# Masks as sixteen 32x32 products, an extra load for their turned copies, and a later start of the adapter loads

## Chip, cores and metric

The kernel runs on all 8 NeuronCores of one Trainium2 chip. Each core computes 512 of the 4096 tokens (2 batches of 2048), and the cores exchange nothing. The metric is the device time in microseconds of the slowest core.

## What is computed

A gated cross-attention block and a mixture of linear adapters, both with a layer norm ahead and a residual. Cut to what matters:

```
xn   = layernorm(x)                      # 2 x 2048 x 512
q    = xn @ Wq ; k, v = context @ Wkv    # 16 heads of 32, 128 context rows
s    = where(mask, -inf, q k^T / sqrt(32))
p    = exp(s - max) / (sum + exp(-max))  # softmax with one padding logit of 0
x    = x + tanh(g0) * (p v @ Wproj + bproj)
W    = sum_k weights[k] * ffn_W[ids[k]]  # 8 adapters of 512 x 512, float32, out of 32
x    = x + tanh(g1) * (layernorm(x) @ W^T + sum_k weights[k] * ffn_b[ids[k]])
```

The mask is a boolean for each token and each of the 128 context rows, the same for all heads.

## The kernel before, in words

Each engine has its own program, written out in order by hand in `flamingo_program`; semaphores join them. Nothing is reordered by a planner: what stands behind a waiting instruction on an engine waits too.

Tokens stand along the free axis (512 columns), channels along the partitions. Queries and keys are made in four groups of four heads: a group g has its 128 channels in the partitions, 32 for each head. The scores of a group go to the PSUM tile `sc`, four banks, one for each head j, each of 128 context rows by 512 tokens. A round g of attention is then:

- TensorE adds the masks: `masks(heads)`, line 728, one product of 128x128 (a bf16 identity, `eye_bf`, by `mask_bf`, which is the mask times -1e38) for each head, which starts the accumulation in its bank. Then `scores(g)`, line 738, adds the scores on top: four heads in four 32-row tiles of the array, float32, so two products each.
- VectorE takes the maxima (`quarter_maxima`, line 466), TensorE turns them (`turn`, line 744), VectorE writes a row of them (`maxima`, lines 471 to 477), TensorE subtracts it from the scores (`subtract_maxima`, line 749, four products of 32x128).
- ScalarE takes the exponentials in two halves of two banks (`exponentials`, line 354), each of which counts `exp_ready` up. A bank is free for the masks of the next round when its half is done.

TensorE fills the time between with the queries of the next group (`queries`, line 711, three products for the high and low halves of a split float32), the keys (`keys`, line 673) and the values (`values`, line 721). Before this change `masks((0, 1))` stands behind the first half of the exponentials, then some filler, then `masks((2, 3))` behind the second half. The masks of round 0 are added early, between the transposes of x, while TensorE waits for inputs. `keep_busy` (line 815) are products of zeros at the start.

Beside the rounds, ScalarE and VectorE mix the adapters into one matrix. ScalarE's program holds `scale_adapter(0)`, `scale_adapter(3)` and `scale_adapter(5)` (line 340) between the rounds, each behind a wait for its adapter; VectorE's holds `add_adapter(1, ...)`, `(2, ...)`, `(4, ...)` (line 504) ahead of and behind the maxima of round 2. GpSimd adds adapters 5 and 6 to 3 (line 277). Behind the rounds come the projection (`project`, line 802), the second layer norm and the adapter products (`adapt`, lines 929 and 941).

The loads. SP issues, in this order and without waits, x in two parts, `first` (context, first keys' and queries' weights, 768 KB), `second` (1 MB: three groups of key weights and one of query weights), `third` (512 KB, query weights), the bias, `wproj` to `wp_sb` (1 MB), and `wv` (1 MB). ScalarE issues `small` to `consts` (148 KB), which holds the identity and the mask as bytes. GpSimd issues the eight adapters with indirect loads of 1 MB each (`load_adapter`, line 229): 0, 1, `b_rows`, 2 behind a wait for `second_in`; adapter k from 3 on behind the landing of adapter k - 3. Ahead of them GpSimd makes `mask_bf` (line 246), `eye_bf` and the inverse deviations; behind adapter 2 it scales the bias (line 263).

ScalarE's part up to round 1, which the steps below follow: `keep_q0(0)`, `high_queries` of the second weights, `keep_q0(1)`, `high_queries` of the third, `high_projection(0)` (line 380, waits for `wp_in`), `keep_q(1)`, `keep_k(1)`, the exponentials of round 0, `keep_k(2)`, `keep_k(3)`, `high_projection(1)`, `padding(0)`, `scale_adapter(0)`, `keep_q(2)` (line 336), the exponentials of round 1.

Of the kernel before, what the change touches and what calls it, by code (L numbers as in the profile page):

```python
# [7 lines left out]
F32, F32R, BF16 = mybir.dt.float32, mybir.dt.float32r, mybir.dt.bfloat16  # L8
U8, I32 = mybir.dt.uint8, mybir.dt.int32
# [4 lines left out]
P = 128  # L14
MASKED = -1e38
# [5 lines left out]

EYE, PICK, GATE, WEIGHT, IDS, ROW, WEIGHT_COL, IDS_COL, MASK, SMALL = 0, 128, 144, 146, 154, 162, 163, 164, 168, 296


def flamingo_program(nc, x, first, small, second, third, wv, wproj, bproj, ffn_w, ffn_b, out):
    TOK, C = x.shape
# [13 lines left out]
    with ctx:  # L40
        def sb(name, shape, dt):
            return ctx.enter_context(nc.sbuf_tensor(name, shape, dt))
# [6 lines left out]
        def sem(name):  # L49
            return ctx.enter_context(nc.semaphore(name))  # L50
# [42 lines left out]
        ones = sb("ones", [P, P], F32R)  # L93
        mask_bf = sb("mask_bf", [P, TOK], BF16)
        eye_bf = sb("eye_bf", [P, P], BF16)
# [22 lines left out]
        def piece(a, n):  # L118
# [10 lines left out]
        pick = consts[:, PICK:PICK + TB]  # L129
        mask_u8 = consts[:, MASK:SMALL].bitcast(U8)  # L130

# [16 lines left out]

        small_in, first_in, second_in, third_in, wv_in, wp_in = (
            sem(n) for n in ("small_in", "first_in", "second_in", "third_in", "wv_in", "wp_in"))  # L150
        x_in = [sem(f"x_in{i}") for i in range(2)]
# [40 lines left out]
        def half(i):  # L192
            return slice(i * HALF, i * HALF + HALF)

        def rows(j):
            return slice(D * j, D * j + D)
# [9 lines left out]
        @block.sync  # L206
        def _(sp):

            x_v = x.rearrange("(i p t) d -> p i t d", p=P, t=2)
            for i in range(2):  # L210
                sp.dma_start(x_sb[:, 2 * i:2 * i + 2, :], x_v[:, i, :, :]).then_inc(x_in[i], 16)
            sp.dma_start(first_sb[:], first).then_inc(first_in, 16)
            sp.dma_start(second_sb[:], second).then_inc(second_in, 16)
            sp.dma_start(third_sb[:], third).then_inc(third_in, 16)
            sp.dma_start(bias_p[:], bproj.partition_broadcast(P)).then_inc(bias_in, 16)
            sp.dma_start(wp_sb[:], wproj).then_inc(wp_in, 16)
            sp.dma_start(wv_sb[:], wv).then_inc(wv_in, 16)
            out_v = out.rearrange("(i p t) d -> p i t d", p=P, t=2)
            for n, (t, columns) in enumerate(OUT_PARTS):
                sp.wait_ge(out_ready, n + 1)  # L220
                sp.dma_start(out_v[:, t // 2, t % 2, columns], x_sb[:, t, columns]).then_inc(stored, 16)
            sp.wait_ge(stored, 16 * len(OUT_PARTS))

        @block.gpsimd
        def _(pool):
# [19 lines left out]
            pool.wait_ge(small_in, 16)  # L245
            nc.gpsimd.tensor_scalar(mask_bf[:], mask_u8, MASKED, 0.0, ALU.mult, ALU.add).then_inc(mask_ready, 1)
            nc.gpsimd.tensor_scalar(eye_bf[:], eye, 1.0, 0.0, ALU.mult, ALU.add).then_inc(eye_ready, 1)
            for t in range(T):
                invert_deviation(t)
            pool.wait_ge(index_ready, 1)  # L250
            pool.wait_ge(second_in, 16)
            load_adapter(0)
# [6 lines left out]


            pool.wait_ge(bias_in, 16)
            pool.wait_ge(tanh_ready, 1)
            nc.gpsimd.tensor_scalar(bias_p[:], bias_p[:], tanh_g[:, 0:1], 0.0, ALU.mult, ALU.add).then_inc(bias_p_ready, 1)

# [48 lines left out]
        def _(act):  # L313
# [58 lines left out]
            keep_xt(3)  # L372
            keep_q0(0)
            high_queries(second_sb[:, 3 * KB * P:4 * KB * P], (1,), second_in)
            keep_q0(1)
            high_queries(third_sb[:], (2, 3), third_in)
# [274 lines left out]
        def _(pe):  # L651
# [73 lines left out]

            def masks(heads):
                for j in heads:
                    mm(sc[:, j, :], eye_bf[:], mask_bf[:], start=True, stop=False, skip_group_check=True)  # L728

# [91 lines left out]
            transpose_x(0)  # L821
            pe.wait_ge(mask_ready, 1)
            pe.wait_ge(eye_ready, 1)
            masks((0, 1))
            transpose_x(1)
            masks((2, 3))
            pe.wait_ge(first_in, 16)
# [5 lines left out]
            queries_0(0, (1, 2))  # L833
            queries_0(1, (0, 2, 1))
            scores(0)

# [7 lines left out]
            keys(3, (0, 1))  # L844
            pe.wait_ge(exp_ready, 1)
            masks((0, 1))
            keys(3, (2, 3))
            pe.wait_ge(exp_ready, 2)
            masks((2, 3))
            scores(1)  # L850
# [7 lines left out]
            values(2, (0,))  # L858
            pe.wait_ge(exp_ready, 3)
            masks((0, 1))  # L860
            values(2, (1,))
            pe.wait_ge(exp_ready, 4)
            masks((2, 3))
            scores(2)
# [7 lines left out]
            numerators(0)  # L872
            pe.wait_ge(exp_ready, 5)
            masks((0, 1))
            pe.wait_ge(exp_ready, 6)
            masks((2, 3))
            scores(3)
# [145 lines left out]
```

## Time and profile before

| | us |
|---|---|
| median of 3 runs | 84.05 |
| lowest and highest | 84.01, 91.5 |
| the profiled execution, its own time | 84.08 |
| span of its slowest core (core 2) | 82.2 |
| spans of the eight cores | 80.6 to 82.2 |

The span runs from the first to the last instruction of a core; 1.9 us of the profiled execution lie around it. Its granted TensorE clock is full on all cores. TensorE has work in 91% of the span, VectorE in 78%, ScalarE in 48%, GpSimd in 44%; the DMA engines are full from about 2 to 48 us. All rows below are of core 2 unless a line says otherwise. In a timeline a row is a start, a busy time, engine, line, operation, output and inputs, shapes, and how many instructions are merged; the brackets hold the idle time ahead of it and what ended that. Lines are those of the kernel before.

### The profile page before, as it was taken

What the parts mean: (1) busy time and instruction counts of PE and PEld (TensorE: products, weight loads), DVE (VectorE), ACT (ScalarE), POOL (GpSimd) and SP (SyncE); (2) the same over time, 40 slices, a digit from 0 to 9 for tenths busy, and PEclk for the clock granted to TensorE, in tenths of its full rate; (3) what the DMA queues carried; (4) which work ended last, traced back from release to release, by engine and by line L of the source; (5) the groups of instructions that cost most, each with busy time, mean ns of one, the idle gap of its engine ahead of it and who ended that gap; (6) DMA issues with size and microseconds to landing.
All of it is one profiled execution on the core that took longest, in us unless ns stands there. A gap on an engine that the chain in (4) does not pass through costs nothing.

```text
span 82.2 us, 1116 instructions; the slowest of 8 cores (80.6 to 82.2 us)
## 1 busy us (share of the span) xinstructions
PE 74.5 (91%) x398; PEld 48.4 (59%) x400; DVE 64.2 (78%) x106; ACT 39.4 (48%) x55; POOL 35.9 (44%) x41
## 2 busy tenths in 40 slices
PE   2999889979998999999999699999999997999960
PEld 2777559937775586556423111488688444867850
DVE  2008995829799779997999799999879998976640
ACT  4100774760299585509766519950800955062000
POOL 2007850187500136544440696998190000399700
PEclk9999999999999999999999999999999999999999
DMA  0899999999999999979999950069900000000651
GB/s 8 205 237 301 283 291 303 313 333 379 319 319 331 322 344 303 327 291 343 279 299 295 363 203 4 0 126 193 191 0 0 0 0 0 0 8 0 255 191 64
DMA packets 3493, 16.49 MB, mean 201 GB/s; under 512 B 408, under 2 KB 792, under 8 KB 2080
## 3 DMA queue, kind: packets, MB, share of 16 engines
q0 software_dynamic: 1472, 9.45, 38.0%
q1 hardware_dynamic: 1872, 6.82, 25.9%
q10 hardware_dynamic: 144, 0.15, 0.9%
q8 instruction: 3, 0.05, 0.3%
q14 instruction: 2, 0.02, 0.1%
HBM read 14.32 MB, written 1.05 MB: 187 GB/s over the span
## 4 chain that ended last, share of the span: by engine, by line
PE 42%; DMA 21%; DVE 14%; ACT 5%; issue 5%; SPq 5%; POOL 3%; POOLq 1%; DVEq 0%
DMA wp_sb<-in_wproj 21%; PE sc L802 7%; PE b L802 6%; PE b L711 5%; PE sc L941 4%; PE b L721 4%; PE b L929 3%; POOL x_sb L297 3%; DVE adapter L504 3%; DVE quarter_max L466 3%; PE sc L738 3%; ACT probs L354 2%; PE sc L728 2%; DVE shift_row L475 2%; DVE lo L518 1%
## 5 line engine op out<-in xcount | busy, mean ns | idle before, releaser
L229 POOL DMA_INDIRECT adapter<-in_ffn_w,w_index x8 | 10.2, 1270 | 18.2 <-DMA adapter<-in_ffn_w,w_index 13.2
L466 DVE TRANSPOSE_TENSOR_REDUCE quarter_max<-sc 128x64 f32<-128x2048 f32 x4 | 9.2, 2298 | 2.0 <-PE sc L738 2.0
L277 POOL TENSOR_TENSOR adapter<-adapter 128x1024 f32<-128x1024 f32 x3 | 7.1, 2379 | 6.0 <-ACT adapter L340 3.9
L297 POOL TENSOR_TENSOR x_sb<-x_sb,bias_f 128x512 f32<-128x512 f32 x4 | 5.1, 1289 | 9.4 <-DVE lo L518 9.4
L815 PE MATMUL b<-shift_row 128*128 128x512 f32 x22 | 7.8, 532 | 1.4 <-DVE shift_row L547 1.4
L340 ACT ACTIVATE adapter<-adapter,mix 128x2048 f32<-128x2048 f32 x3 | 6.0, 2007 | 5.1 <-DMA adapter<-in_ffn_w,w_index 5.1
L815 PEld LDWEIGHTS b<-shift_row 128*128 128x128 f32 x22 | 5.9, 273 | 3.0 <-DVE shift_row L547 1.4
L354 ACT ACTIVATE probs<-sc 128x1024 f32<-128x1024 f32 x6 | 5.8, 1026 | 3.5 <-PE sc L749 3.5
L504 DVE SCALAR_TENSOR_TENSOR adapter<-adapter,mix 128x1024 f32<-128x1024 f32 x6 | 7.3, 1272 | 0.0
L447 DVE BATCH_NORM_STATS2 bn<-x_sb 128x6 f32<-128x512 f32 x4 | 2.7, 686 | 4.8 <-DMA x_sb<-in_x 4.8
L738 PE MATMUL sc<-q_sb,k_sb 32*128 32x512 f32 x32 | 4.6, 640 | 0.5 <-issue 0.5
L728 PE MATMUL sc<-mask_bf,eye_bf 128*128 128x512 bf16 x14 | 4.2, 380 | 0.6 <-ACT probs L354 0.4
L271 POOL TENSOR_TENSOR o_lo<-o_sb,o_hi 128x512 fp32r<-128x512 f32 x3 | 4.1, 1484 | 1.0 <-ACT o_hi L384 1.0
L721 PE MATMUL b<-wv_sb,first_sb 128*128 128x256 f32 x16 | 4.3, 392 | 0.0
L380 ACT CAST wp_hi<-wp_sb 128x1024 fp32r<-128x1024 f32 x2 | 2.1, 1048 | 4.0 <-DMA wp_sb<-in_wproj 4.0
L384 ACT CAST o_hi<-o_sb 128x512 fp32r<-128x512 f32 x4 | 2.5, 618 | 2.9 <-DVE o_sb L493 2.9
L941 PE MATMUL sc<-adapter,probs 128*128 128x512 f32 x8 | 3.7, 602 | 0.0
L721 PEld LDWEIGHTS b<-wv_sb,first_sb 128*128 128x128 f32 x16 | 2.9, 189 | 1.4 <-issue 1.0
L711 PE MATMUL b<-hi 128*128 128x512 f32 x12 | 3.7, 427 | 0.0
L455 DVE TENSOR_TENSOR lo<-b,hi 128x512 fp32r<-128x512 f32 x4 | 2.8, 690 | 1.1 <-ACT hi L328 1.1
L711 PE MATMUL b<-hi,lo 128*128 128x512 f32 x12 | 3.6, 407 | 0.0
L711 PE MATMUL b<-lo,hi 128*128 128x512 f32 x12 | 3.5, 398 | 0.0
(136 smaller groups left out, 178.4 us busy)
## 6 DMA issues: line engine op xcount, KB each, us to landing
x_sb<-in_x SPq DMA_DIRECT2D x2, 512.0 KB, 6.3
second_sb<-in_second SPq DMA_DIRECT2D x1, 1024.0 KB, 12.9
wp_sb<-in_wproj SPq DMA_DIRECT2D x1, 1024.0 KB, 17.4
wv_sb<-in_wv SPq DMA_DIRECT2D x1, 1024.0 KB, 22.6
adapter<-adapter POOLq DMA_DIRECT2D x2, 512.0 KB, 5.5
first_sb<-in_first SPq DMA_DIRECT2D x1, 768.0 KB, 10.1
out<-x_sb SPq DMA_DIRECT2D x3, 256.0 KB, 2.3
third_sb<-in_third SPq DMA_DIRECT2D x1, 512.0 KB, 13.8
```

The source lines that it names most:

```text
L229: nc.gpsimd.indirect_dma_start(out=adapter[k], out_offset=None, in_=ffn_w, in_offset=bass.IndirectOffsetOnAxis(ap=w_index[:, k:k + 1], axi ...
L277: nc.gpsimd.tensor_tensor(adapter[3][:, columns_of(i)], adapter[3][:, columns_of(i)], adapter[k][:, columns_of(i)], ALU.add).then_inc(pool ...
L297: nc.gpsimd.tensor_tensor(x_sb[:, t, :], x_sb[:, t, :], bias_f[:], ALU.add).then_inc(x1b_ready, 1)
L354: nc.scalar.activation(PROBS[g][:, heads, :], sc[:, heads, :], ACT.Exp, scale=SCALE).then_inc(exp_ready, 1)
L466: nc.vector.tensor_reduce(quarter_max[:, :, 0:TB], sc[:].rearrange("p h (b i) -> p h b i", i=BLOCK), AX.X, ALU.max, apply_transpose=True). ...
L504: nc.vector.scalar_tensor_tensor(out=adapter[0][:, part], in0=adapter[k][:, part], scalar=mix[:, k:k + 1], in1=adapter[0][:, part], op0=AL ...
L711: last = mm(b4[:], (WQ_LO if product == 2 else WQ_HI)[g][:, k, :], (xt_lo if product == 1 else xt_hi)[:, k, :], start=(step == 0), stop=(s ...
L721: last = mm(b7[:, half(i)], ctx_t[:, k, :], wv_sb[:, k, half(i)], start=(k == 0 and i == 0), stop=(k == KB - 1), skip_group_check=True)
L738: last = mm(sc[:, j, :], k_sb[rows(j), g, :], q_sb[rows(j), g % 2, :], start=False, stop=True, skip_group_check=True)
L802: last = mm(PROJ_BANK[t], (o_lo if product == 2 else o_hi)[:, g, tile(t)], (wp_lo if product == 1 else wp_hi)[:, g, :], start=(g == 0 and ...
L815: mm(b4[:], zeros[:, 0:P], zeros, start=True, stop=True)
L941: last = mm(FFN_BANK[0], probs[1][:, 0, k * P:k * P + P], four(adapter[0])[:, k, :], start=(k == 0), stop=(k == KB - 1))
```

## The change

The mask is no longer part of `small`: a new input `masks` (128 x 4 x 512 bytes, 256 KB) holds four copies, copy j turned by 32 j partitions. SP loads it between `first` and `second`. GpSimd converts it in two pieces to `mask_bf`, now 128 x 4 x 512 bf16. `masks(heads)` becomes `add_masks()`: for each head j four products of a 32x32 block of the identity; product r reads the partitions of quadrant r of copy j and writes quadrant q = (r + j) mod 4 of bank j. Over the four heads all sixteen pairs (r, q) occur once. It is called once a round, right ahead of `scores(g)`, behind both halves of the exponentials of the round before.

On GpSimd the bias is scaled ahead of the adapter loads, and these wait for `wp_in` in place of `second_in`. On ScalarE `keep_q0(1)` stands ahead of `high_queries` of the second weights.

```diff
@@ -19,10 +19,10 @@
 CENTRED_BY_ACT = (1, 2, 3)
 
 
-EYE, PICK, GATE, WEIGHT, IDS, ROW, WEIGHT_COL, IDS_COL, MASK, SMALL = 0, 128, 144, 146, 154, 162, 163, 164, 168, 296
-
-
-def flamingo_program(nc, x, first, small, second, third, wv, wproj, bproj, ffn_w, ffn_b, out):
+EYE, PICK, GATE, WEIGHT, IDS, ROW, WEIGHT_COL, IDS_COL, SMALL = 0, 128, 144, 146, 154, 162, 163, 164, 168
+
+
+def flamingo_program(nc, x, first, small, masks, second, third, wv, wproj, bproj, ffn_w, ffn_b, out):
     TOK, C = x.shape
     M = P
     D = C // HEADS
@@ -91,7 +91,8 @@
         inv_x = sb("inv_x", [P, GROUPS, TB], F32)
         inv_rows = sb("inv_rows", [P, TB, BLOCK], F32)
         ones = sb("ones", [P, P], F32R)
-        mask_bf = sb("mask_bf", [P, TOK], BF16)
+        mask_bf = sb("mask_bf", [P, HG, TOK], BF16)
+        mask_u8 = sb("mask_u8", [P, HG, TOK], U8)
         eye_bf = sb("eye_bf", [P, P], BF16)
         tanh_g = sb("tanh_g", [P, 2], F32)
         mix = sb("mix", [P, NK], F32)
...
@@ -192,6 +192,9 @@
         def half(i):
             return slice(i * HALF, i * HALF + HALF)
 
+        def quadrant(q):
+            return slice(BLOCK * q, BLOCK * q + BLOCK)
+
         def rows(j):
             return slice(D * j, D * j + D)
 
@@ -210,6 +213,7 @@
             for i in range(2):
                 sp.dma_start(x_sb[:, 2 * i:2 * i + 2, :], x_v[:, i, :, :]).then_inc(x_in[i], 16)
             sp.dma_start(first_sb[:], first).then_inc(first_in, 16)
+            sp.dma_start(mask_u8[:], masks).then_inc(masks_in, 16)
             sp.dma_start(second_sb[:], second).then_inc(second_in, 16)
             sp.dma_start(third_sb[:], third).then_inc(third_in, 16)
             sp.dma_start(bias_p[:], bproj.partition_broadcast(P)).then_inc(bias_in, 16)
@@ -243,12 +247,19 @@
             nc.gpsimd.memset(quarter_max[:], 0.0).then_inc(blank_ready, 1)
             pool.wait_ge(half_ready, 1)
             pool.wait_ge(small_in, 16)
-            nc.gpsimd.tensor_scalar(mask_bf[:], mask_u8, MASKED, 0.0, ALU.mult, ALU.add).then_inc(mask_ready, 1)
             nc.gpsimd.tensor_scalar(eye_bf[:], eye, 1.0, 0.0, ALU.mult, ALU.add).then_inc(eye_ready, 1)
             for t in range(T):
                 invert_deviation(t)
+            pool.wait_ge(masks_in, 16)
+            for i in range(2):
+                nc.gpsimd.tensor_scalar(mask_bf[:, 2 * i:2 * i + 2, :], mask_u8[:, 2 * i:2 * i + 2, :], MASKED, 0.0,
+                                        ALU.mult, ALU.add).then_inc(mask_ready, 1)
             pool.wait_ge(index_ready, 1)
-            pool.wait_ge(second_in, 16)
+
+            pool.wait_ge(bias_in, 16)
+            pool.wait_ge(tanh_ready, 1)
+            nc.gpsimd.tensor_scalar(bias_p[:], bias_p[:], tanh_g[:, 0:1], 0.0, ALU.mult, ALU.add).then_inc(bias_p_ready, 1)
+            pool.wait_ge(wp_in, 16)
             load_adapter(0)
             load_adapter(1)
             nc.gpsimd.indirect_dma_start(
@@ -257,10 +268,6 @@
             ).then_inc(b_in, 16)
             load_adapter(2)
 
-
-            pool.wait_ge(bias_in, 16)
-            pool.wait_ge(tanh_ready, 1)
-            nc.gpsimd.tensor_scalar(bias_p[:], bias_p[:], tanh_g[:, 0:1], 0.0, ALU.mult, ALU.add).then_inc(bias_p_ready, 1)
 
             for k in range(3, NK):
                 pool.wait_ge(w_in[k - 3], 16)
@@ -371,8 +378,8 @@
             keep_xt(2)
             keep_xt(3)
             keep_q0(0)
+            keep_q0(1)
             high_queries(second_sb[:, 3 * KB * P:4 * KB * P], (1,), second_in)
-            keep_q0(1)
             high_queries(third_sb[:], (2, 3), third_in)
 
             def high_projection(i):
@@ -723,9 +730,13 @@
                 if k == KB - 1 and 1 in halves:
                     last.then_inc(v_mm, 1)
 
-            def masks(heads):
-                for j in heads:
-                    mm(sc[:, j, :], eye_bf[:], mask_bf[:], start=True, stop=False, skip_group_check=True)
+            def add_masks():
+
+                for j in range(HG):
+                    for r in range(P // BLOCK):
+                        q = (r + j) % (P // BLOCK)
+                        mm(sc[quadrant(q), j, :], eye_bf[quadrant(r), quadrant(r)], mask_bf[quadrant(r), j, :], start=True, stop=False,
+                           skip_group_check=True)
 
             def scores(g):
                 if g == 0:
@@ -819,11 +830,7 @@
             keep_busy(WARM_UP_X)
             pe.wait_ge(small_in, 16)
             transpose_x(0)
-            pe.wait_ge(mask_ready, 1)
-            pe.wait_ge(eye_ready, 1)
-            masks((0, 1))
             transpose_x(1)
-            masks((2, 3))
             pe.wait_ge(first_in, 16)
             pe.wait_ge(zero_ready, 1)
             keys(0)
@@ -832,6 +839,9 @@
             transpose_x(3)
             queries_0(0, (1, 2))
             queries_0(1, (0, 2, 1))
+            pe.wait_ge(eye_ready, 1)
+            pe.wait_ge(mask_ready, 2)
+            add_masks()
             scores(0)
 
             queries(1, range(10))
@@ -842,11 +852,9 @@
             subtract_maxima(0)
             keys(2)
             keys(3, (0, 1))
-            pe.wait_ge(exp_ready, 1)
-            masks((0, 1))
             keys(3, (2, 3))
             pe.wait_ge(exp_ready, 2)
-            masks((2, 3))
+            add_masks()
             scores(1)
 
             queries(2, range(11))
@@ -856,11 +864,9 @@
             subtract_maxima(1)
             values(1, (0, 1))
             values(2, (0,))
-            pe.wait_ge(exp_ready, 3)
-            masks((0, 1))
             values(2, (1,))
             pe.wait_ge(exp_ready, 4)
-            masks((2, 3))
+            add_masks()
             scores(2)
 
             values(3, (0, 1))
@@ -870,10 +876,8 @@
             subtract_maxima(2)
             sums(0, ALL)
             numerators(0)
-            pe.wait_ge(exp_ready, 5)
-            masks((0, 1))
             pe.wait_ge(exp_ready, 6)
-            masks((2, 3))
+            add_masks()
             scores(3)
 
             pe.wait_ge(q_ready, GROUPS - 1)
@@ -1004,13 +1008,13 @@
     cores = []
     for c in range(CORES):
         b, rows = c // per, slice(c % per * tok, (c % per + 1) * tok)
-        own = small.copy()
 
         by_tile = mask[b, rows].reshape(2, P, 2, P).transpose(3, 0, 2, 1).reshape(P, tok)
-        own[:, MASK:SMALL] = np.ascontiguousarray(by_tile.astype(np.uint8)).view(np.float32)
+
+        turned = np.stack([np.roll(by_tile.astype(np.uint8), -D * j, axis=0) for j in range(HG)], 1)
         here = rows_over_partitions(context[b].T).reshape(P, KB * P)
         cores.append({'x': np.ascontiguousarray(x[b, rows]),
-                      'first': np.concatenate([here, group(wkv, 0), group(wq, 0)], 1), 'small': own, **shared})
+                      'first': np.concatenate([here, group(wkv, 0), group(wq, 0)], 1), 'small': small, 'masks': turned, **shared})
 
     nc = bacc.Bacc("TRN2", target_bir_lowering=False, num_devices=CORES)
     args = [nc.dram_tensor(f"in_{name}", a.shape, mybir.dt.from_np(a.dtype), kind="ExternalInput").ap()
```

## Rows read from the trace of the kernel before

**Rows 1.** The chain of waits, whole span: start us, us, what.

```profile
4.72 17.40 DMA wp_sb<-in_wproj
...
22.14 1.05 ACT wp_hi L380
...
33.39 0.43 PE sc L728 x2
```

**Rows 2.** Timeline of ScalarE: start us, us, engine, line, operation, idle before.

```profile
28.26 2.01 ACT L340 ACTIVATE adapter<-adapter,mix 128x2048 f32<-128x2048 f32 x1 [1.03 <-DMA adapter<-in_ffn_w,w_index]
...
31.95 1.94 ACT L354 ACTIVATE probs<-sc 128x1024 f32<-128x1024 f32 x2 [0.85 <-PE sc L749]
...
36.81 2.01 ACT L340 ACTIVATE adapter<-adapter,mix 128x2048 f32<-128x2048 f32 x1 [2.82 <-DMA adapter<-in_ffn_w,w_index]
38.72 0.67 ACT L403 ACTIVATE v_sb<-b,tanh_g 128x512 f32<-128x512 f32 x1
39.96 0.59 ACT L336 COPY q_sb<-b 128x512 f32<-128x512 f32 x1 [0.57 <-PE b L711]
40.47 1.94 ACT L354 ACTIVATE second_sb<-sc 128x1024 f32<-128x1024 f32 x2
```

**Rows 3.** Timeline of VectorE, 30 to 47 us.

```profile
32.48 3.67 DVE L504 SCALAR_TENSOR_TENSOR adapter<-adapter,mix 128x1024 f32<-128x1024 f32 x3
36.07 2.31 DVE L466 TRANSPOSE_TENSOR_REDUCE quarter_max<-sc 128x64 f32<-128x2048 f32 x1
...
39.91 3.63 DVE L504 SCALAR_TENSOR_TENSOR adapter<-adapter,mix 128x1024 f32<-128x1024 f32 x3
...
44.59 2.25 DVE L466 TRANSPOSE_TENSOR_REDUCE quarter_max<-sc 128x64 f32<-128x2048 f32 x1
```

**Rows 4.** Timeline of TensorE, three stretches.

```profile
17.17 1.14 PE L738 MATMUL sc<-q_sb,k_sb 32*128 32x512 f32 x8 [0.46 <-issue]
...
22.46 0.51 PE L749 MATMUL sc<-shift_row,ones 32*128 32x512 f32 x4
22.90 1.70 PE L673 MATMUL b<-first_sb,second_sb 128*128 128x128 f32 x12
...
25.73 0.60 PE L728 MATMUL sc<-mask_bf,eye_bf 128*128 128x512 bf16 x2
26.27 1.14 PE L738 MATMUL sc<-q_sb,k_sb 32*128 32x512 f32 x8
```

**Rows 5.** Timeline of GpSimd, whole span.

```profile
6.66 0.62 POOL L246 TENSOR_SCALAR mask_bf<-consts 128x512 bf16<-128x512 uint8 x1 [5.56 <-DMA consts<-in_small]
...
16.11 1.23 POOL L229 DMA_INDIRECT adapter<-in_ffn_w,w_index  x1 [4.44 <-DVE w_index L566]
...
31.60 1.78 POOL L229 DMA_INDIRECT adapter<-in_ffn_w,w_index  x1 [2.19 <-DMA adapter<-in_ffn_w,w_index]
...
52.84 1.89 POOL L287 DMA_DIRECT2D adapter<-adapter  x2
```

**Rows 6.** DMA view, 16 to 20.7 us, the only queue listed: packets, MB, share.

```profile
q1 hardware_dynamic: 256, 1.63, 99.3%
```

**Rows 7.** DMA view, 16 to 21 us, GpSimd queue.

```profile
q0 software_dynamic: 4, 0.03, 2.3%
```

**Rows 8.** Timeline of GpSimd on core 5, 14 to 19.2 us.

```profile
14.98 1.23 POOL L229 DMA_INDIRECT adapter<-in_ffn_w,w_index  x1 [4.07 <-DVE w_index L566]
```

**Rows 9.** DMA view of core 5, 14 to 19.2 us, the only queue listed.

```profile
q1 hardware_dynamic: 347, 1.78, 101.2%
```

**Rows 10.** Windows of half a microsecond: PE, PEld, DVE, ACT, POOL, PEclk, DMA share, GB/s.

```profile
35.00:35.50 0.50, 0.50 (x8) 0.00 (x0) 0.50 (x1) 0.00 (x0) 0.50 (x1) 1.00 0.29 115
```

**Rows 11.** DMA view, 52.8 to 54.3 us: all packets.

```profile
DMA packets 0, 0.00 MB, mean 0 GB/s; under 512 B 0, under 2 KB 0, under 8 KB 0
```

**Rows 12.** DMA view, 21 to 30 us, SP queue.

```profile
q1 hardware_dynamic: 58, 0.35, 11.2%
```

**Rows 13.** DMA view, 22.14 to 49.5 us, GpSimd queue.

```profile
q0 software_dynamic: 1156, 8.18, 91.0%
```

More of the change, by code:

```diff
@@ L129, in flamingo_program @@
         pick = consts[:, PICK:PICK + TB]
-        mask_u8 = consts[:, MASK:SMALL].bitcast(U8)
         sc = ps("sc", [P, HG, TOK])
@@ L146, in flamingo_program @@
         FFN_BANK = (sc[:, 2, :], sc[:, 3, :], b4[:], b5[:], b6[:])
-        small_in, first_in, second_in, third_in, wv_in, wp_in = (
-            sem(n) for n in ("small_in", "first_in", "second_in", "third_in", "wv_in", "wp_in"))
+        small_in, masks_in, first_in, second_in, third_in, wv_in, wp_in = (
+            sem(n) for n in ("small_in", "masks_in", "first_in", "second_in", "third_in", "wv_in", "wp_in"))
         x_in = [sem(f"x_in{i}") for i in range(2)]
```

## The prediction, written before the changed kernel was run

> **What bounds the kernel now.** I read the chain of waits first. It follows the last store back through the projections and the three later softmax rounds to the transfer of the projection's weights, `wp_sb`, which lands 17.4 us after its issue, at 22.1 us, and lets ScalarE start line 380 [rows 1]. ScalarE's own timeline comes second: behind line 380 stand the query copies, the exponentials and, between them, the scaling of adapters 0, 3 and 5 (line 340). Each scaling starts the moment its adapter lands, after an idle time: 1.03 us for adapter 0, 2.82 us for adapter 3 [rows 2]. VectorE's timeline is third: three adapter additions (line 504) run from 32.5 to 36.1 us, and the maxima of round 2 start behind them at 36.07 us; the maxima of round 3 start at 44.59 us [rows 3]. So up to about 48 us every round passes through two in-order engines that hold adapter work between their softmax steps, and adapters arrive just in time. Lateness of an adapter has little slack: after adapter 0 ScalarE waits 0.85 us ahead of the exponentials of round 1 and 0.57 us ahead of the query copy of round 2 [rows 2], and that is what an adapter may slip unnoticed.
>
> **Mask products.** Before, four products of 128x128 cost 0.43 us a pair [rows 1]. Half of them stand behind the second half of the exponentials and are on the path: 25.73 to 26.27 us, 0.54 us with the change to the 32-row tiles of the scores [rows 4]. After, all sixteen stand there. The nearest row for tiles that lie beside each other is line 749: four products of 32x128 cost 0.44 us from the first start to the next 128-row product, hardly more than the pair above [rows 4]. With sixteen different tiles I take 0.44 us plus twelve more starts of about 0.01 us (an estimate; four starts are seen together in 0.51 us of busy time), 0.55 us: no change on the path (ends: 0.44 us, and 16 x 0.215 = 3.44 us if they run one by one). In round 0 they stand in TensorE's wait of 0.46 us for the query copy [rows 4], so some 0.1 us shows at most. The 0.43 us a round that TensorE no longer spends behind the first exponentials was filler: VectorE starts the next maxima behind its own list.
>
> The Trainium skill, "TensorEngine Tiling (Array Packing)", Gotcha 1 of its restrictions, speaks against this edit: different row tiles cannot access the same PSUM bank at the same time, and here the four products of one bank come from four row tiles. Line 749 writes four banks from four row tiles, so no row of this case shows the new pattern; by the rule the sum would be the 3.44 us end, which is a rival below.
>
> **Masks to bf16.** GpSimd converts 512 columns in 0.62 us [rows 5]; two pieces of 1024 take 2 x 1.24 = 2.5 us by proportion (lower end 2 x 0.62). The masks load behind the first weights, land near 13 us and are ready near 15.5 us, before 16.7 us where they are wanted. If they came later, round 0 would slip by the difference. The move of `keep_q0(1)` ahead of a cast costs nothing: that cast waited for the second weights, and ScalarE then waits for `wp` until 22.1 us [rows 1].
>
> **The loads.** 256 KB of masks are added and 64 KB of the constants dropped, 0.2 MB ahead of the second weights, the third, the bias, `wp` and `wv`. The queue moves 1.63 MB in 4.7 us, 347 GB/s [rows 6], so each lands 0.6 us later: the second weights near 15.6, the third near 17.6, both ahead of their use. For `wp` something comes off: the adapters' packets no longer share the engines. But their first packets come only at 20.8 to 21 us (four by 21 us [rows 7]), so they shared just the last 1.2 us; at half the rate that is worth 0.6 us. The two cancel: `wp` lands at 22.1 us as before (ends 21.3 and 22.8). Line 380 starts as before.
>
> **Adapter 0, the term that decides.** Before, its issue starts at 16.11 us [rows 5]. From 16 to 20.7 us the view lists the SP queue's 256 packets and no other queue [rows 6], and the first four of the GpSimd queue fall between 20.7 and 21 us [rows 7]: 4.7 us from issue to first byte. Is that a fixed delay or a place behind the SP queue's packets? Core 5 issues at 14.98 us [rows 8] and up to 19.2 us the view again lists the SP queue alone [rows 9], over 4.2 us too, with the SP queue at another point. And where nothing is queued ahead the same delay shows: adapter 4 is issued at 31.60 us [rows 5], the adapters in flight run dry, and at 35 to 35.5 us the DMA share falls to 0.29 [rows 10], some 3.5 us behind that issue. The other end is a plain copy that GpSimd issues at 52.84 us [rows 5]: no packet up to 54.3 us [rows 11], 1.5 us or little more. I take 4.7 us as fixed for this indirect load, since it is the same operation, and keep 1.5 us as an end.
>
> "DMA: Bandwidth & Descriptors" of the Trainium skill, section Specifications, gives about 1 us from a GpSimd issue to the first byte. The trace shows 4.7 us for the indirect load. By the page's figure nearly all of the loss below would vanish; that is a rival.
>
> After, GpSimd waits for `wp` (22.1 us). Queued behind that wait are all adapter loads and `b_rows`; the bias scaling is moved ahead of it and stays early. The first packet comes at 22.15 + 4.7 = 26.85 us. Meanwhile the SP queue runs dry: 0.35 MB are left at 21 us [rows 12], with the masks 0.55 MB, 1.6 us at 347 GB/s, so from about 23 us the DMA engines do nothing for nearly 4 us. Before, they were full until 48 us, so this time comes back nowhere: 8.18 MB of adapters took from 22.14 to some 49 us [rows 13], 3.4 us for each 1.05 MB. Adapter 0 lands 4.2 us after its first packet (3.4 us of transfer and some 0.8 us for the slowest engine, an estimate; before, shared with `wv`, it was 7.4 us), at 31.1 us instead of 28.3. The others follow at 3.2 us, a value between the 3.4 of the whole and the 2.85 seen from adapter 0 to adapter 3 (28.26 to 36.81 us [rows 2]): adapter 2 at 37.5, adapter 3 at 40.7 instead of 36.8, adapter 4 at 43.9, adapter 5 at 47.1.
>
> What follows, step by step:
> - Round 1: adapter 0 at 31.1, scaled in 2.0, query copy 0.5: exponentials at 33.6 instead of 31.95 us, 1.65 late [rows 2].
> - VectorE: adapter 2 at 37.5, one addition of 1.25: maxima of round 2 at 38.75 instead of 36.07, 2.7 late [rows 3].
> - Round 2: adapter 3 at 40.7, scaling 1.9, `v_sb` 0.65, copy 0.5 [rows 2]: exponentials at 43.75 instead of 40.47, 3.3 late.
> - VectorE: the additions behind the maxima end with adapter 4's at 43.9 + 2.5 = 46.4, the inverse sums take 1.1: maxima of round 3 at 47.5 instead of 44.59, 2.9 late [rows 3].
> - Round 3: adapter 5 at 47.1, scaled and the bias copied by 49.7, ahead of the shift of round 3. No more is added. Adapter 7 lands near 53.5, its scaling is due at 51.4 + 2.9 = 54.3: hidden.
> From there the projections and the second half follow engine behind engine and carry the 2.9 us along. The profiled execution has 84.08 us, 82.2 in the span and 1.9 around it; that is the median of 84.05 but for 0.03. The sum is 82.2 + 2.9 + 1.9 = 87.0 us. Ends: 85.3 (`wp` at 21.3, adapter 0 in 3.4 us) and 88.5 (`wp` at 22.8, 4.7 us, 3.3 us apart).
>
> **Rivals.**
> A. Not slower: the first packet comes 1.5 us after an issue when the queue is empty [rows 11]. Then it is at 23.7 us, hardly any idle time; adapter 0 lands at 27.9, adapter 3 at 37.5, 0.7 us late against a slack of 0.57. The kernel stays at 84.1 us. It decides below about 3 us of delay. For it: the plain copy; against it: the dip of rows 10.
> B. The sixteen products run one by one (the rule above): 3.44 instead of 0.54 us on the path, 2.9 us in each of four rounds. The adapters' lateness hides behind that: 84.1 + 11.6 = 95.7 us. Nothing in rows speaks for it, line 749 only partly against it.
> C. `wp` lands well ahead, near 20.5 us, because the adapters' load had disturbed more than their packets show, and the adapters start early enough. ScalarE is then ready 0.75 us sooner, but VectorE's list from maxima to maxima lets only some 0.4 us through: 83.6 us.
> D. Between A and the forecast, a delay near 3.2 us: 85.5 us.
>
> **How the numbers follow.** Forecast 0.62, A 0.15, B 0.08, C 0.07, D 0.08. The predicted time is the forecast's, 87.0 us. The range leaves out B and a little at the ends: 83.9 to 89.0. Within 2% (82.4 to 85.7, about what a measurement can tell from no change): A, most of C, half of D and a corner of the forecast, 0.25. Faster by over 2%: 0.03. Slower: 0.72.
>
> **What would show it.** In the new profile: line 380 near 22.1 us; an issue of adapter 0 right behind it; a hole in the DMA row between 23 and 27 us; line 340's first start near 31 us with an idle time of some 3 us; the maxima of round 2 near 38.8 us; mask products at about 0.55 us a round. It is wrong if there is no hole (A), if the scores start over 3 us behind the exponentials (B), or if line 380 starts near 20.5 us (C).

## The result, and the profile after

The changed kernel takes 89.19 us (median of 4; 88.41 to 90.83) against 84.03 us, a ratio of 1.0566, 95% interval [1.0441, 1.0691]. In a later comparison it was 1.0668 [1.0598, 1.0739]. The forecast was 87.0 us, slower by over 2%, in a range of 83.9 to 89.0: the direction came as forecast, and the median lies 0.19 us above the range. A ratio with an interval compares executions that are classed as fast, so it is not the quotient of the medians (1.061 here), and the reduced clock that is counted below shows in such executions too: on 9 of 16 cores, against 1 of 128 before. The time is that of the slowest of eight cores, and in the profiled execution (89.36 us) several cores show a reduced clock; the rows of core 6, the slowest, are used up to 51.5 us, where its clock is full.

The page of the changed kernel: busy tenths in 40 slices of 2.19 us, the granted clock, the share of the DMA engines and what they moved.

```profile
PE   3999869999969994692988659999999998899970
PEclk9999999999999999999999975999999999999999
DMA  0999999999306999999999980006980000000641
GB/s 0 234 220 256 302 364 291 285 334 348 154 15 195 382 337 303 266 311 330 322 345 337 337 360 30 4 0 129 204 154 0 0 0 0 0 0 0 240 180 60
```

The hole is at 22 to 28 us (154, 15, 195 GB/s), deepest at 24 to 26, where the forecast had 23 to 27. GpSimd on core 6 (start, us, operation, idle before): the masks are converted by 15.2 us, the bias is scaled at 19 us, and adapter 0 is issued right behind `wp` (the projection's weights, `wp_sb` in the rows).

```profile
12.66 2.51 POOL L255 TENSOR_SCALAR mask_bf<-mask_u 128x1024 bf16<-128x1024 uint8 x2 [0.89 <-DMA mask_u<-in_masks]
18.99 0.70 POOL L261 TENSOR_SCALAR bias_p<-bias_p,tanh_g 128x512 f32<-128x512 f32 x1 [3.81 <-issue]
22.56 1.97 POOL L233 DMA_INDIRECT adapter<-in_ffn_w,w_index  x1 [2.87 <-DMA wp_sb<-in_wproj]
```

ScalarE on core 6; these rows answer to [rows 1] (line 380 is now L387) and [rows 2].

```profile
22.29 1.05 ACT L387 CAST wp_hi<-wp_sb 128x1024 fp32r<-128x1024 f32 x1 [3.68 <-DMA wp_sb<-in_wproj]
...
31.35 2.00 ACT L347 ACTIVATE adapter<-adapter,mix 128x2048 f32<-128x2048 f32 x1 [4.14 <-DMA adapter<-in_ffn_w,w_index]
33.26 0.56 ACT L343 COPY q_sb<-b 128x512 f32<-128x512 f32 x1
33.72 1.94 ACT L361 ACTIVATE probs<-sc 128x1024 f32<-128x1024 f32 x2
...
41.24 2.01 ACT L347 ACTIVATE adapter<-adapter,mix 128x2048 f32<-128x2048 f32 x1 [5.47 <-DMA adapter<-in_ffn_w,w_index]
...
44.18 1.95 ACT L361 ACTIVATE second_sb<-sc 128x1024 f32<-128x1024 f32 x2
```

`wp` is as late as before, 22.3 us. Adapter 0 is scaled 3.1 us later than in [rows 2], adapter 3 4.4 us later; those rows are of core 2, the slowest before. As a mean over the eight cores adapter 0 is scaled 1.8 us later (29.0 against 27.2) and adapter 3 3.8 us later (39.9 against 36.1). VectorE on core 6, for [rows 3]: it now waits for adapters between its maxima, which start 3.1 and 4.5 us later.

```profile
38.01 1.28 DVE L511 SCALAR_TENSOR_TENSOR adapter<-adapter,mix 128x1024 f32<-128x1024 f32 x1 [1.24 <-DMA adapter<-in_ffn_w,w_index]
39.21 2.31 DVE L473 TRANSPOSE_TENSOR_REDUCE quarter_max<-sc 128x64 f32<-128x2048 f32 x1
...
45.54 2.48 DVE L511 SCALAR_TENSOR_TENSOR adapter<-adapter,mix 128x1024 f32<-128x1024 f32 x2 [1.25 <-DMA adapter<-in_ffn_w,w_index]
...
49.08 2.25 DVE L473 TRANSPOSE_TENSOR_REDUCE quarter_max<-sc 128x64 f32<-128x2048 f32 x1
```

The chain of waits goes through the same place: behind `wp_sb` two adapter transfers, one after the other, where before the softmax rounds stood.

```profile
24.83 9.43 DMA adapter<-in_ffn_w,w_index
...
34.52 10.99 DMA adapter<-in_ffn_w,w_index
```

TensorE on core 6. Sixteen mask products take 0.37 us from their first start to that of the scores (25.88 to 26.25), less than the 0.54 us of the pair that stood there [rows 4]. Eight products of line 778 take 1.04 us at 44.75 us and 1.94 at 51.73: from 51.5 us the clock is at 1.2 GHz for 3.4 us.

```profile
25.88 0.44 PE L738 MATMUL sc<-mask_bf,eye_bf 32*32 32x512 bf16 x16 [0.68 <-ACT probs L361]
26.25 1.14 PE L749 MATMUL sc<-q_sb,k_sb 32*128 32x512 f32 x8
...
44.75 1.04 PE L778 MATMUL b<-probs,v_sb 128*32 128x512 f32 x8
...
51.73 1.94 PE L778 MATMUL b<-probs,v_sb 128*32 128x512 f32 x8
```

The windows of core 6 (PE, PEld, DVE, ACT, POOL busy, granted clock, DMA share, GB/s) show the hole and the fall in one row each:

```profile
24.00:26.00 2.00, 1.28 (x24) 1.09 (x24) 2.00 (x4) 2.00 (x5) 1.70 (x2) 1.00 0.04 16
...
51.50:54.90 3.40, 3.40 (x17) 0.71 (x21) 2.99 (x6) 0.45 (x1) 3.29 (x2) 0.50 0.30 128
```

**The same in two numbers for each core.** Every execution lists span and granted clock of its eight cores. Each core of each execution counted once, the kernel before shows a clock below 0.99 on 2 of 168 (21 executions on three chips), the changed kernel on 19 of 40 and, in the later comparison, on 21 of 32. (The 91.5 us execution of before is not among the 21; its cores are not on record.) The cores at full clock have mean spans of 81.2 to 81.6 us before and 84.0 and 84.2 us after. So the loss has two parts: lateness, 2.8 us as a mean over the cores that keep their clock, and on top the clock of cores that lose it. The experiments below are read by these two numbers too. The mean hides how uneven the lateness is: in the profiled execution cores 0, 2 and 7, where `wp` lands at 20.1 to 20.2 us, end 0.8 to 1.6 us later than in the profile before, and core 1, where it lands at 22.3, 5.3 us later.

**The two parts on the slowest cores.** Core 1 is at full clock up to its last half microsecond and ends only 0.4 us ahead of core 6:

```profile
core 1: 87.1 us, clock 0.998
core 6: 87.5 us, clock 0.980
```

Its maxima of round 3 stand behind adapter 4, as on core 6. On core 4 (last row) VectorE is ready for them at 47.5 us and waits 2.00 us for the scores, which are made at half clock:

```profile
45.91 2.48 DVE L511 SCALAR_TENSOR_TENSOR adapter<-adapter,mix 128x1024 f32<-128x1024 f32 x2 [1.75 <-DMA adapter<-in_ffn_w,w_index]
...
49.44 2.25 DVE L473 TRANSPOSE_TENSOR_REDUCE quarter_max<-sc 128x64 f32<-128x2048 f32 x1
```

```profile
49.54 2.32 DVE L473 TRANSPOSE_TENSOR_REDUCE quarter_max<-sc 128x64 f32<-128x2048 f32 x1 [2.00 <-PE sc L749]
```

From the start of these maxima to the end of the span every core of the profile before takes 37.6 to 37.7 us; core 1 takes 37.7 and core 6, with its fall at 51.5 us, 38.4. So of the 5.3 us between core 2 before (82.2) and core 6 after (87.5), 4.5 are lateness that is there at 49.1 us, ahead of any fall, and some 0.75 are clock. On core 4 the clock cost up to 2.0 us.

### The profile page after: what moved, and what is told of

It reads as the page before. It is cut to its first block, busy times and chain, and to the rows that moved or that the text cites. A ratio compares the mean times of both kernels' runs of the same rounds, so it can differ in the third digit from the quotient of the medians.

```text
span 87.5 us, 1215 instructions; the slowest of 8 cores (81.7 to 87.5 us)
## 1 busy us (share of the span) xinstructions
PE 74.5 (85%) x448; PEld 48.0 (55%) x448; DVE 65.1 (74%) x106; ACT 39.0 (45%) x55; POOL 41.1 (47%) x42
## 4 chain that ended last, share of the span: by engine, by line
DMA 42%; PE 29%; DVE 9%; SPq 5%; POOL 5%; issue 5%; POOLq 1%; ACT 1%; DVEq 0%
DMA adapter<-in_ffn_w,w_index 23%; DMA wp_sb<-in_wproj 19%; PE sc L813 6%; PE b L813 6%; PE sc L945 4%; PE b L778 4%; PE b L933 3%; POOL x_sb L304 3%; DVE quarter_max L473 2%; POOL adapter L233 2%; SPq L216 2%; DVE adapter L511 1%; DVE lo L525 1%; DVE x_sb L631 1%; PE sc L793 1%
## 5 line engine op out<-in xcount | busy, mean ns | idle before, releaser
L233 POOL DMA_INDIRECT adapter<-in_ffn_w,w_index x8 | 12.5, 1565 | 13.7 <-DMA adapter<-in_ffn_w,w_index 10.2
L347 ACT ACTIVATE adapter<-adapter,mix 128x2048 f32<-128x2048 f32 x3 | 6.0, 2004 | 11.4 <-DMA adapter<-in_ffn_w,w_index 11.4
L738 PE MATMUL sc<-mask_bf,eye_bf 32*32 32x512 bf16 x64 | 1.8, 385 | 3.0 <-ACT probs L361 2.6
L755 PE MATMUL b<-consts,quarter_max 128*128 128x128 f32 x4 | 1.3, 337 | 3.0 <-DVE quarter_max L473 3.0
L793 PE MATMUL b<-probs,ones 128*32 128x512 f32 x24 | 3.2, 599 | 0.8 <-DVE z_x L491 0.5
L387 ACT CAST wp_hi<-wp_sb 128x1024 fp32r<-128x1024 f32 x2 | 2.1, 1072 | 3.7 <-DMA wp_sb<-in_wproj 3.7
```

The source lines that it names most:

```text
L233: nc.gpsimd.indirect_dma_start(out=adapter[k], out_offset=None, in_=ffn_w, in_offset=bass.IndirectOffsetOnAxis(ap=w_index[:, k:k + 1], axi ...
L347: nc.scalar.activation(adapter[k], adapter[k], ACT.Copy, scale=mix[:, k:k + 1]).then_inc(scaled, 1)
```

## The experiments

**The masks' part alone.** The changed kernel with GpSimd's wait and order as before:

```diff
-pool.wait_ge(bias_in, 16) ... bias_p scaled
-pool.wait_ge(wp_in, 16)
+pool.wait_ge(second_in, 16)
 load_adapter(0) ... load_adapter(2)
+pool.wait_ge(bias_in, 16) ... bias_p scaled
```

> The changed kernel with GpSimd's part put back: the adapter loads wait for the second weights again and the bias is scaled behind adapter 2. Masks, their load and the sixteen products stay. Theory (all of the loss is the late adapters): adapter 0 is issued near 16.2 us, its scaling starts near 28.5 us, ratio to before 0.995 to 1.01. Rival (the sixteen products, or the 192 KB more ahead of the weights, carry a part): ratio 1.02 or more.

85.34 us, ratio 1.0139 [1.0021, 1.0258]. The masks' part is a small loss: its interval starts just above no change and reaches past 2%. Full-clock cores have 81.9 us (before 81.4), and 10 of 32 cores show a reduced clock. Core 1 of the profile shows where (TensorE: the turn of the maxima and the products behind it, at half clock although adapter 5 was scaled there at 42.3 us, no later than on other cores of before (41.1 to 43.8)):

```profile
45.62 0.48 PE L756 MATMUL b<-consts,quarter_max 128*128 128x128 f32 x1 [1.30 <-DVE quarter_max L474]
46.02 1.94 PE L779 MATMUL b<-probs,v_sb 128*32 128x512 f32 x8
```

**The gate alone.** The kernel before with the bias scaled first and `wp_in` waited for instead of `second_in`:

> The kernel before with nothing but GpSimd's part of the change: bias scaled first, adapter loads behind the projection's weights. Theory: as slow as the changed kernel, ratio 1.04 to 1.07, with a hole in the DMA row near 23 to 26 us. Rival (the masks' part carries the loss): ratio within 0.99 to 1.01.

87.52 us, the median of 85.94, 86.62, 88.42 and 89.74, beside 84.2: a ratio of medians of 1.039, with the two ends at 1.02 and 1.07. Full-clock cores have 83.0 us, 1.7 more than before; only 3 of 32 show a reduced clock. The wait is the larger part, and with the masks' old products in place it costs mostly lateness: the slowest core of the 88.42 us execution has 86.3 us at full clock.

**A third place for the gate.** The changed kernel, waiting for the third weights:

```diff
-pool.wait_ge(wp_in, 16)
+pool.wait_ge(third_in, 16)
```

> The changed kernel with the adapter loads behind the third weights in place of the projection's; the bias scaling ahead of them sets the issue near 19.7 us, 2.9 us sooner than in the changed kernel and 3.5 us later than before. Theory (the adapters' lateness beyond a slack of about 1 us is what is lost): no hole in the DMA row, adapter 0 lands near 29 to 29.5 us, ratio 1.005 to 1.025. Rival (any start behind the second weights costs the same): ratio above 1.04.

85.32 us, 1.0157 [1.0076, 1.0237], the same as without the gate. Adapter 0 is issued at 18.1 to 19.5 us, 2.0 to 4.3 us later than before, and scaled at 26.3 to 28.0 us, no later. So the first 3.4 us of the move, the mean over the cores, are free: the first packets wait less. On core 0 the issue is GpSimd's row, and the DMA view from there to 21.1 us has its first packet:

```profile
18.75 1.24 POOL L233 DMA_INDIRECT adapter<-in_ffn_w,w_index  x1 [0.18 <-issue]
```

```profile
q1 hardware_dynamic: 100, 0.75, 95.8%
q0 software_dynamic: 1, 0.01, 3.5%
```

That is at most 2.35 us from the issue, half of the 4.7 us of [rows 5, 7].

**What makes up the 4.7 us.** Two kernels asked that. The first is the kernel before with the maxima of round 0 taken twice, the first time into a spare tile:

```diff
+if g == 0:
+    nc.vector.tensor_reduce(spare[:, :, 0:TB], ... ALU.max, apply_transpose=True)
```

> The kernel before with the maxima of round 0 taken twice on VectorE, the first time into a spare tile; 2.3 us more on VectorE from 18.5 us. It tells what the 4.7 us between the issue of adapter 0 and its first packet are. A fixed delay, or a place behind the SP queue's packets: first packets of the GpSimd queue stay at 20.8 us. VectorE's maxima hold up GpSimd's descriptors: first packets move to the end of the second maxima, near 23.1 us.

VectorE is now busy with them from 18.11 to 22.6 us on core 0, and the first packet of the GpSimd queue still comes between 20.0 and 20.5 us, behind an issue at 15.74 (DMA view, 15.74 to 20.5 us). VectorE's maxima are not what holds it; its operations on two SBUF tiles were not tested.

```profile
18.11 2.32 DVE L468 TRANSPOSE_TENSOR_REDUCE spare<-sc 128x64 f32<-128x2048 f32 x1 [1.56 <-PE sc L742]
20.35 2.27 DVE L470 TRANSPOSE_TENSOR_REDUCE quarter_max<-sc 128x64 f32<-128x2048 f32 x1
```

```profile
q1 hardware_dynamic: 241, 1.61, 100.2%
q0 software_dynamic: 1, 0.01, 0.4%
```

The second is the kernel before with `w_index` computed early and no wait for the second weights, so that adapter 0 is issued at 11 to 13 us:

```diff
-pool.wait_ge(second_in, 16)
 # VectorE: w_index computed ahead of its other work
```

> The kernel before with the adapters' indices computed ahead of the normalised x on VectorE and no wait for the second weights: adapter 0 is issued near 12 us, while over 3 MB of the SP queue are still to move. Fixed delay behind a busy SP queue (some 3.5 us from the end of the issue): first packets near 16.5 to 17 us. Strict order behind the SP queue's packets: first packets near 20 us as before. If they come early, the projection's weights land 1 to 2 us later and the time is 0 to 1.5 us longer.

On core 1 the issue starts at 12.95 us and the first packet comes at 17.4 us (the view to 17.5 us has one). What was left for the SP queue then is in the view from 17.5 to 30 us: 1.75 MB, where before 0.35 to 0.8 MB were left at the first packet (0.39 on core 2; [rows 12] count from 21 us).

```profile
q0 software_dynamic: 356, 2.49, 57.7%
q1 hardware_dynamic: 253, 1.75, 41.1%
```

So it is neither a place behind all of the SP queue's packets nor a fixed time. Over the cores of all kernels in this document the first packet comes 4.1 to 5.3 us behind the start of the issue where the SP queue has 1.4 MB or more left at the issue's end, and 2.0 to 3.1 us with 0.5 to 0.9 MB (the gate on the third weights). With almost nothing left it varies: in the profile of the changed kernel it is 1.9 to 2.1 us on six cores and 3.6 and 4.0 on two, in its second profile, further down, 1.9 us on two cores and 2.6 to 3.8 on six, and with the gate alone 1.9 us on four and 2.5 to 3.2 on four. Core 2's issue, and the DMA view from 20 to 22.5 us (that to 22.3 us has none of q0):

```profile
20.41 1.24 POOL L233 DMA_INDIRECT adapter<-in_ffn_w,w_index  x1 [2.50 <-DMA wp_sb<-in_wproj]
```

```profile
q1 hardware_dynamic: 74, 0.48, 49.5%
q0 software_dynamic: 4, 0.03, 7.5%
```

The early issue gained nothing: its median is 89.23 us beside 84.25, and `wp` lands at 22 to 24.6 us, as the adapters' packets then share the DMA engines with it. Half of its 24 cores also show a reduced clock. That sharing is what a later issue avoids.

**The price of turned masks.** The masks' part alone, with all sixteen products on the diagonal (row tile and column tile the same, the four copies not turned):

```diff
-q = (r + j) % (P // BLOCK)
+q = r
-np.roll(by_tile.astype(np.uint8), -D * j, axis=0)
+by_tile.astype(np.uint8)
```

> As the kernel with GpSimd's part put back, but the sixteen products all on the diagonal tiles (r, r), with four unturned copies of the mask: four different tiles in place of sixteen. Theory (different tiles lie beside each other, the same tile queues): four products of one bank together, four times in turn, from the first mask product to the scores 0.9 to 1.05 us in place of 0.37. Rival (what matters is only the issue of sixteen short products): 0.4 to 0.5 us as with the turned copies.

Core 0: 0.97 us from the mask products to the scores, against 0.37 us with the turned copies, which use sixteen different tiles of the array. The time is 86.86 us (two executions) beside 84.25, or 1.031.

```profile
24.57 1.04 PE L739 MATMUL sc<-mask_bf,eye_bf 32*32 32x512 bf16 x16 [0.43 <-ACT probs L362]
25.54 1.14 PE L750 MATMUL sc<-q_sb,k_sb 32*128 32x512 f32 x8
```

The Trainium skill, "TensorEngine Tiling (Array Packing)", Gotcha 1, says that different row tiles cannot access the same PSUM bank simultaneously. With sixteen tiles, four row tiles for one bank, the 0.37 us of the trace don't bear that out: the sum by that rule was 3.44 us. Nor do the 0.97 us of the diagonal, where the four products of one bank come from four row tiles too.

**Filler against the clock.** Four kernels give TensorE extra products whose results nobody needs. First in the later rounds: on the changed kernel (20 small products ahead of the masks of round 2, 24 ahead of a turn, the sums of round 1 twice), and on the masks' part alone (only the sums twice):

```diff
+fill(20) ... fill(24)
-sums(1, ALL)
+sums(1, ALL, 2)
```

> The changed kernel with work for TensorE in its waits: 20 products of 128 columns ahead of the masks of round 2, 24 ahead of the turn of round 2, and the sums of round 1 computed twice. The adapters stay as late. Theory (a part of the loss is TensorE's clock, which falls behind the longer waits): granted clock 0.99 or more on nearly all cores, ratio 1.02 to 1.04. Rival (lateness alone): ratio 1.05 to 1.065 as for the changed kernel.

> The kernel with GpSimd's part put back and the sums of round 1 computed twice, 0.9 us of products in TensorE's wait ahead of the turn of round 3. Theory (the 1.4% of that kernel come from the clock behind this longer wait, since the masks' products are shorter): granted clock full, ratio 0.995 to 1.008. Rival (the later weights): ratio 1.012 or more.

The first: 90.35 us, 1.0754 [1.0672, 1.0835]; reduced clock on 15 of 48 cores instead of about half, but full-clock cores at 85.4 us, 1.2 more: this filler delays an in-order engine by more than the clock gives back. The second: 86.62 us, 1.024 [1.0143, 1.0337]; reduced clock on 6 of 48 cores instead of 10 of 32, full-clock cores at 82.3 us, and no gain in all. The fall of the middle rounds is gone from its profile; what remains is one ahead of them, on core 5, while the first products and queries are made:

```profile
5.60:12.40 6.80, 4.62 (x22) 2.92 (x20) 4.76 (x14) 2.86 (x5) 3.50 (x8) 1.00 0.97 291
12.40:19.20 6.80, 5.88 (x27) 5.88 (x28) 3.25 (x6) 2.09 (x5) 2.84 (x4) 0.50 0.98 303
```

The mask products of before stood at 9 to 11 us, between the first turns, where TensorE now waits. So two kernels put filler there, two products behind each of the first two turns, on the masks' part alone and on the changed kernel, with the changed kernel itself beside them:

```diff
 transpose_x(0)
+keep_busy(2)
 transpose_x(1)
+keep_busy(2)
```

> The first undo (masks by 16 products, adapter 0 issued as before: 1.0139 [1.0021, 1.0258]) with TensorE given filler products behind the turns of the first and of the second x tile, where the mask products of before stood. Theory (what is left of the loss without the gate is TensorE's clock, which falls around 11.5 to 19 us on some cores now that the early mask products are gone): no core shows a granted clock near half between 11 and 20 us, ratio 0.995 to 1.008. Rival 1 (the masks' part costs by its loads or by the bias and mask conversions on GpSimd): the clock is full early and the ratio stays at 1.012 or more. Rival 2 (the clock falls for another reason): half clock between 11 and 20 us on a core all the same.

> The changed kernel with the same filler products behind the turns of the first and the second x tile. Theory (lateness of adapter 0 makes most of the loss, the early clock drop a part): adapter 0 is scaled at 30 to 31.5 us as in the changed kernel, the early half clock on cores 0 to 3 is gone, ratio 1.035 to 1.052. Rival (the early drop costs nothing on the path once the adapter is late): 1.053 to 1.065, as the changed kernel beside it.

> The changed kernel once more, as the measure for the others of this call on the same chip: 1.045 to 1.065 of the kernel before.

The first: 86.53 us, 1.025 [1.0183, 1.0317], where the theory had 1.008 at most. Its profile has no reduced clock ahead of 45 us on any core, as the theory wants, and the full-clock cores are at 81.5 us, 0.2 from before. But 11 of 32 cores show a reduced clock, now in the middle; core 0 sets the time with it:

```profile
44.00:46.70 2.70, 1.32 (x9) 0.19 (x8) 2.63 (x5) 2.18 (x2) 0.10 (x1) 1.00 1.02 300
46.70:53.50 6.80, 6.05 (x29) 1.42 (x33) 5.59 (x11) 3.22 (x6) 4.88 (x3) 0.50 0.33 129
```

The second: 89.94 us (88.13 to 89.99) beside 89.56 us (87.83 to 90.83) of the changed kernel. Nothing is gained; 24 of 40 cores show a reduced clock, as 21 of 32 without the filler. Its profile has no early fall, but neither has that of the changed kernel beside it (in the first profile one core had one), so this pair doesn't test what the early fall costs. Filler at one place moved the fall or left it, and no kernel had it at both. That the masks' loss is mostly clock is likely, not shown: the full-clock cores are 0.2 to 0.7 us later too in the three kernels with the masks' part, and no kernel had the larger loads with the old products, which would price the loads by themselves.

**An attempt at a faster kernel.** The kernel before, with four additions of the bias to x and half of `wp_lo` moved from VectorE to GpSimd:

> The kernel before, with the four additions of the bias to x and the second half of the projection weights' low part moved from VectorE to GpSimd, behind adapter 0's issue. Theory (VectorE's run from 22 to 28 us stands ahead of the low queries' last part and adapter 0's addition, and GpSimd idles there): ratio 0.985 to 1.0, quarter_max of round 0 ends earlier by about 1 us. Rival (GpSimd's issues of adapters 1 and 2 come behind its own slower additions, and the two engines slow each other): 1.0 to 1.03, additions of over 1 us each on GpSimd, and adapter 1 issued behind 30 us.

88.20 us, 1.0521 [1.0469, 1.0573]: slower, and by more than the rival had. GpSimd takes 1.74 us for an addition that took VectorE 0.62, and while it makes `wp_lo` (40.05 to 42.65 us) VectorE's three adapter additions take 5.74 us instead of 3.63 [rows 3]. Core 3, GpSimd and then VectorE:

```profile
20.62 6.96 POOL L268 TENSOR_TENSOR x_sb<-x_sb,bias_p 128x512 f32<-128x512 f32 x4
...
40.05 2.60 POOL L275 TENSOR_TENSOR wp_lo<-wp_sb,wp_hi 128x1024 fp32r<-128x1024 f32 x1
```

```profile
37.98 5.74 DVE L513 SCALAR_TENSOR_TENSOR adapter<-adapter,mix 128x1024 f32<-128x1024 f32 x3
```

The full-clock cores, only 8 of 32, have 81.8 us, 0.6 more than before. The clock fell on the other 24; on seven cores of the profile it falls at 45 to 49 us, behind maxima of round 3 that start at 44.8 us as a mean, 1.1 later than before. It is the plainest case of the second part of the loss: a microsecond of delay, and 4 us in the time. The Trainium skill, "SBUF — State Buffer", Who interferes with whom, says that a VectorE instruction with two inputs in SBUF contends with a GpSimd instruction that reads SBUF. The 5.74 us agree.

## Why the prediction was right in sign and short in size

- **The mask products** were put at 0.55 us a round; they take 0.37. Nothing on the path changed, as forecast, and the rival of products one by one is out. But "filler" was priced at nothing, and that is the first step that failed. With the 128x128 products, TensorE had 0.6 us more work a round (the pages have 4.2 us for the four rounds before, 1.8 after) and some at 9 to 11 us; without them 10 of 32 cores show a reduced clock, and the kernel is 1.4% slower before adapter 0 moves at all. That the missing work is the cause of the falls is inferred; filler in its place did not bring the clock back.
- **The masks' conversion** (2.5 us, done at 15.2 against 15.5 forecast) and **`wp` at 22.1** (22.3 on core 6; 20.1 to 22.4 over the cores, before 19.9 to 22.1) came as worked out. Rival C fell with them.
- **Adapter 0's first packet** "4.7 us as fixed" is the second step that failed. It is 1.9 to 2.1 us on six cores, and 3.6 and 4.0 us on cores 1 and 6, so on the two that the sum has to describe it was nearly right, which is luck, as the delay is not a fixed one. Their first issue is busy 1.97 us instead of 1.24 and starts inside VectorE's operation on two SBUF tiles (22.24 to 23.4 us on core 6). That can't be all, as with the gate alone issues of 1.23 us have first packets 2.5 to 3.2 us behind them on four cores; the cause stays open.
- **The hole** is there, also where the delay is short. Rival A had the delay right for six cores and the consequence wrong: core 4 has its first packet 1.95 us behind the issue and yet scales adapter 0 at 29.9 us and adapter 3 at 41.3 (before 27.8 and 36.4), since the transfers start behind `wp` in any case. Adapter 0 took 6.0 us from its first packet there and 4.8 on core 6, where 4.2 were forecast.
- **The spacing**, 3.2 us an adapter, was close: 9.9 us for three on core 6, 3.3 each. On cores whose adapter 0 came early it is larger (11.4 us for three on core 4): adapter 3 is late by the bytes that were not moved in the hole, whatever adapter 0 does.
- **The steps behind it**: exponentials of round 1 at 33.7 us (forecast 33.6), maxima of round 2 at 39.2 (38.75), exponentials of round 2 at 44.2 (43.75), maxima of round 3 at 49.1 (47.5). The last is 1.6 us off: adapter 4 landed at 45.5 instead of 43.9.
- **The sum** of 2.9 us was made for the slowest core, and there it is short. The mis-sized term is the landing of adapter 4: 45.5 us on core 6 and 45.9 on core 1, where 43.9 was forecast, so that the maxima of round 3 start 4.5 and 4.85 us late and not 2.9. What stands behind them carries that on, as forecast. The 0.75 us of clock on core 6, and up to 2.0 on core 4, no step had. That the full-clock cores show 2.8 us as a mean is no confirmation of the 2.9: it averages cores that are 1 us late with cores that are 5 us late. Over the five executions the slowest full-clock core has 85.7 us as a mean, against 82.4 before, and the slowest of all 87.3, so about 1.6 us are left for the clock of the core that ends last; that is an upper end, as the latest cores may also be those that lose it most.
- **The two parts of the change**: the gate alone gives 1.7 us on full-clock cores and 3.9% (medians) with few clock falls, the masks alone 0.5 us and 1.4%.

## What to carry to other kernels

Work that is off the path may still hold TensorE's clock (inferred here, not shown): before pricing a removed product at nothing, look whether TensorE idles around it, and read span and clock of every core, since one late core, or one at half clock for a few microseconds, sets the time of all eight. Hold a transfer back only as long as the queue in front of it is full: behind the third weights it was free, behind `wp` it left the DMA engines idle, and bytes not moved then come back at the end of the list. Filler moved the clock's fall to another place or delayed the work behind it; the four tries gained nothing.

## What the hardware showed unexpectedly

- The first packet of an indirect load comes 4.1 to 5.3 us behind its issue beside a full SP queue (1.4 MB or more left). Beside an almost empty one it comes, on six of eight cores of the profile of the changed kernel, 1.9 to 2.1 us behind it, which is 0.7 to 0.9 us behind the issue's end; other cores and kernels have up to 4.4 us there. "DMA: Bandwidth & Descriptors" of the Trainium skill, Specifications, gives about 1 us: of these rows only the shortest, counted from the issue's end, agree.
- Sixteen 32x32 products of 512 columns on sixteen tiles take 0.37 us, on four tiles 0.97 us.
- TensorE's clock falls to 1.2 GHz for 3.4 or 6.8 us, in the rows shown here behind a stretch in which the engine waited: 1.32 us busy of 2.7 ahead of the fall on core 0 above.
